# Own terms of a graph kernel's neighbour rounds computed in phase two and joined by VectorE; the last node block ahead of the pair keys

**Profiler page.** The page is one execution under the profiler, slowest core; times in us unless marked ns, Lnnn a source line. Parts: engine busy times, 40 slices in busy tenths (PEclk is TensorE's granted clock), DMA queues, the critical chain, the costliest instruction groups (busy, mean ns, idle before and its releaser), DMA issues. The chain is left out here.

```text
span 2275.3 us, 45196 instructions
## 1 busy us (share of the span) xinstructions
PE 1961.0 (86%) x13510; PEld 1233.3 (54%) x13510; DVE 1565.1 (69%) x6142; ACT 701.5 (31%) x1231; POOL 1559.2 (69%) x1623
## 2 busy tenths in 40 slices
PE   8699999999899999899687787887888888798696
PEld 5365566666566566566344444544445544444366
DVE  5576666767667677667698778777678777777532
ACT  2233333333333333333133333332233232333210
POOL 1677777777777777777677777777777777777100
PEclk9999998999999999999798788797788787888687
DMA  2333333333333333332344433343334344333455
GB/s 70 85 90 86 82 85 82 85 91 87 79 92 84 81 93 84 81 90 79 95 135 109 108 101 102 105 105 101 100 97 112 100 103 102 102 89 82 172 220 218
DMA packets 192478, 231.34 MB, mean 102 GB/s; under 512 B 101886, under 2 KB 113279, under 8 KB 190803
## 3 DMA queue, kind: packets, MB, share of 16 engines
q1 hardware_dynamic: 134114, 173.03, 22.6%
q0 software_dynamic: 51584, 52.93, 13.0%
q10 hardware_dynamic: 6528, 2.41, 0.5%
HBM read 174.99 MB, written 53.23 MB: 100 GB/s over the span
## 5 line engine op out<-in xcount | busy, mean ns | idle before, releaser
L660 POOL DMA_INDIRECT arena<-send_tab,src_all x796 | 764.7, 961 | 305.1 <-issue 246.7
L660 POOL DMA_INDIRECT more_slots<-send_tab,src_all x784 | 753.2, 961 | 239.1 <-issue 238.8
L853 ACT ACTIVATE arena<-ps_pre,packed 128x512 f32<-128x512 f32 x303 | 208.3, 687 | 846.0 <-PE ps_pre L1156 509.7
L1177 PEld LDWEIGHTS ps_seg<-arena 128*64 128x64 f32 x4848 | 290.6, 148 | 186.3 <-issue 177.6
L1700 DVE TENSOR_REDUCE var_buf<-arena 128x8 f32<-128x520 f32 x303 | 209.0, 691 | 261.8 <-ACT arena L858 261.7
L1102 PE MATMUL ps_y<-w_bd,arena 128*128 128x128 f32 x2424 | 387.7, 308 | 0.0
L1102 PEld LDWEIGHTS ps_y<-w_bd,arena 128*128 128x128 f32 x2424 | 326.0, 209 | 77.1 <-issue 77.1
L1177 PE MATMUL ps_seg<-arena 128*64 128x38 f32 x4848 | 327.0, 239 | 4.5 <-DVE agg L1731 4.5
L858 ACT ACTIVATE arena<-ps_y 128x512 f32<-128x512 f32 x303 | 180.9, 597 | 418.7 <-PE ps_y L1102 408.7
L1654 DVE TENSOR_SCALAR arena<-arena 128x500 bf16<-128x500 f16 x808 | 283.3, 355 | 34.7 <-PE ps_zt L1084 17.3
L1156 PE MATMUL ps_pre<-arena,packed 128*128 128x512 f32 x404 | 266.1, 745 | 3.0 <-ACT arena L864 3.0
(11 more groups left out here) (229 smaller groups left out, 2276.9 us busy)
## 6 DMA issues: line engine op xcount, KB each, us to landing
arena<-rel_dram SPq DMA_DIRECT2D x202, 228.0 KB
arena<-pairs_dram SPq DMA_DIRECT2D x10, 3087.5 KB, 16.2
e_dram<-arena SPq DMA_DIRECT2D x101, 256.0 KB
arena<-e_dram SPq DMA_DIRECT2D x101, 256.0 KB
pairs_dram<-arena SPq DMA_DIRECT2D x88, 237.5 KB
arena<-send_tab,src_all POOLq DMA_INDIRECT x796
more_slots<-send_tab,src_all POOLq DMA_INDIRECT x784
prw_ring<-recv_parts SPq DMA_DIRECT2D x404, 14.2 KB
```

The lines of the kernel that those rows point to most:

```text
L660: nc.gpsimd.indirect_dma_start(out=g_deep[rows_slot(p, c)][:, t, :], out_offset=None, in_=rows_tab, in_offset=bass.IndirectOffsetOnAxis(ap ...
L853: nc.scalar.activation(h_buf[i], ps_pre[i][:, :], ACT.Silu, bias=bias).then_inc(h, 1)
L1177: last = mm(ps_seg[at:at + rows, 2 * hf * WCOLS:(2 * hf + 1) * WCOLS], z, ohe_ring[u][:, t, :], start=j == 0, stop=j == J - 1)
```

**Timings so far.**

- median of 3 runs: 2277.84 us
- profiled execution, its own time: 2277.09 us
- span of its profile: 2275.3 us
- TensorE (PE) busy: 1961.0 us, 86%
- VectorE (DVE) busy: 1565.1 us, 69%
- GpSimd (POOL) busy: 1559.2 us, 69%
- ScalarE (ACT) busy: 701.5 us, 31%

**Task.**

```python
for s in range(2):
    e = e + ln(mlp([e, n[senders], n[receivers]]))
    agg = segment_sum(e, receivers)
    n = n + ln(mlp([n, agg]))
x1 = ln(x + decode(n))
h = relu(mean_of_neighbours(x1) @ W1_l + b1 + x1 @ W1_r)
y = mean_of_neighbours(h) @ W2_l + b2 + h @ W2_r
out = ln(x1 + y)
```

**Modification.** The own terms of the first round, x1 @ W1_r + b1, are computed in phase two, as two more steps of each node block, and kept in agg's rows. In the first pass VectorE adds them to the product of the means (join), and ScalarE applies the ReLU to the joined rows. W2_l and W2_r stand side by side, so one product per tile gives the rows for the second round and its own terms; VectorE adds the latter to x1, and own_rows keeps the bias alone. Between the phases VectorE makes the first two chunks' one-hots after step 4 of the last node block, and the pair keys after all its steps. Blocks 4 and 5 have 3 tiles each instead of 4 and 2. Two semaphores are merged into another one.

```diff
-TILES_OF = [4, 4, 4, 4, 4, 2, 3]
+TILES_OF = [4, 4, 4, 4, 3, 3, 3]
 FIRST_TILE = [sum(TILES_OF[:b]) for b in range(len(TILES_OF))]
-READY = [17, 33, 50, 66, 83, 91, NCH - 1]
-START = [0, 15, 31, 47, 64, 80, 89]
+READY = [17, 33, 50, 66, 79, 91, NCH - 1]
+START = [0, 15, 31, 47, 64, 76, 89]
 NB = len(TILES_OF)
...
 BATCH_TILES = [(FIRST_TILE[bs[0]], sum(TILES_OF[b] for b in bs)) for bs in BATCHES]
-STEPS = (6, 9)
+STEPS = (6, 10)
 WIPE = 2
...
           [("s_w1l", SROWS, D_SAGE), ("s_w1r", D_NODE, D_SAGE), ("eyes", SROWS, D_NODE)] +
-          [(n, D_SAGE, D_NODE) for n in ("s_w2l", "s_w2r")] +
+          [("s_w2", D_SAGE, 2 * D_NODE)] +
           [(n, 1, D_NODE) for n in ("dec_b1", "s_b2")] +
...
                                          ACT.Copy).then_inc(nb["x1f"], 1)
+                if j == 9:
+                    act.wait_ge(sg["own"], b + 1)
+                    nc.scalar.activation(own_fm[:, block_cols(b)], ps_node[0:D_SAGE, 0:w], ACT.Identity,
+                                         bias=s_b1[:, :]).then_inc(sg["held"], 1)
...
             def relu(k, b):
-                w = TILES_OF[b] * P
-                act.wait_ge(sg["pre"], k + 1)
-                nc.scalar.activation(h_fm[:, block_cols(b)], ps_pre[k % 2][0:D_SAGE, 0:w], ACT.Relu,
-                                     bias=s_b1[:, :]).then_inc(sg["h"], 1)
+                act.wait_ge(sg["joined"], k + 1)
+                nc.scalar.activation(h_fm[:, block_cols(b)], h_fm[:, block_cols(b)], ACT.Relu,
+                                     bias=zero[0:D_SAGE, :]).then_inc(sg["h"], 1)
...
                     else:
-                        pe.wait_ge(nb["x1f"], b)
+                        pe.wait_ge(sg["held"], b)
                     mm(ps_node[0:D, 0:w], w_n[p][:, :], n_fm[:, cols], start=True, stop=False)
...
                     last.then_inc(nb["x1t"], 1)
+                if j == 8:
+                    pe.wait_ge(nb["x1f"], b + 1)
+                    mm(ps_node[0:D_SAGE, 0:w], s_w1r[:, :], x1_fm[:, cols], start=True, stop=True).then_inc(sg["own"], 1)
...
                 w = TILES_OF[b] * P
-                y = ps_pre[k % 2][0:D_SAGE, 0:w]
-                pe.wait_ge(nb["x1f"], NB)
-                wait(pe, sg["h"], k - 1)
+                wait(pe, sg["joined"], k - 1)
                 pe.wait_ge(sg["aggd"], k + 1)
-                mm(y, s_w1r[:, :], x1_fm[:, block_cols(b)], start=True, stop=False)
-                mm(y, s_w1l[:, :], aggd[k % 2][:, 0:w], start=False, stop=True).then_inc(sg["pre"], 1)
+                mm(ps_pre[k % 2][0:D_SAGE, 0:w], s_w1l[:, :], aggd[k % 2][:, 0:w],
+                   start=True, stop=True).then_inc(sg["pre"], 1)
...
                     at = (FIRST_TILE[b] + j) * P
-                    last = mm(ps_y[k % 2][:, j * D_NODE:(j + 1) * D_NODE], h_fm[:, at:at + P], s_w2l[:, :],
+                    last = mm(ps_y[k % 2][:, 2 * j * D_NODE:2 * (j + 1) * D_NODE], h_fm[:, at:at + P], s_w2[:, :],
                               start=True, stop=True)
...
                    start=True, stop=False)
-                for t in range(NT):
-                    mm(ps_y[0][:, t * D_NODE:(t + 1) * D_NODE], h_fm[:, t * P:(t + 1) * P], s_w2r[:, :],
-                       start=False, stop=False)
...
                 if c == END + 1:
+                    late_one_hots(0)
+                if c == END + 4:
                     dve.wait_ge(PH[0]["rows_in"], NCH)
...
                         receivers_one_hot(1, n, 0, n)
-                    late_one_hots(0)
-                if c == END + 2:
-                    pair_keys()
...
+                if p == 1 and not g:
+                    pair_keys()
                 if g:
...
+            def join(k, b):
+                cols = block_cols(b)
+                dve.wait_ge(sg["held"], b + 1)
+                dve.wait_ge(sg["pre"], k + 1)
+                v.tensor_tensor(h_fm[:, cols], ps_pre[k % 2][0:D_SAGE, 0:TILES_OF[b] * P], own_fm[:, cols],
+                                ALU.add).then_inc(sg["joined"], 1)
+
             def keep_t2(k, b):
-                n, lo = TILES_OF[b], FIRST_TILE[b]
+                rows = slice(FIRST_TILE[b], FIRST_TILE[b] + TILES_OF[b])
+                both = ps_y[k % 2][:, 0:2 * TILES_OF[b] * D_NODE].rearrange("p (j s d) -> p j s d", s=2, d=D_NODE)
                 dve.wait_ge(sg["tab"], k + 1)
-                v.tensor_copy(t2_em[:, lo:lo + n, :], ps_y[k % 2][:, 0:n * D_NODE]
-                              .rearrange("p (j d) -> p j d", d=D_NODE)).then_inc(sg["x1"], 1)
+                v.tensor_copy(t2_em[:, rows, :], both[:, :, 0, :])
+                v.tensor_tensor(x1_em[:, rows, :], x1_em[:, rows, :], both[:, :, 1, :], ALU.add).then_inc(sg["x1"], 1)
...
                         mean_in(k, RANK[0][k])
+                    for k in ranks_at(0, n - 1):
+                        join(k, RANK[0][k])
                     for k in ranks_at(0, n - 2):
...
                         mean_in(k, k)
+                        join(k, k)
                     if k:
```

More of the change, by code:

```diff
@@ L126, in build @@
         h_fm = n_fm[0:D_SAGE, :]
+        own_fm = agg[0:D_SAGE, 0, :]
         tab_all = agg2[:, 0:NT * 2 * D].rearrange("p (t s d) -> p t s d", s=2, d=D)
@@ L150, in build @@
         eyes = W["eyes"]
-        s_w1l, s_w1r, s_b1, s_w2l, s_w2r, s_b2 = (W[n] for n in ("s_w1l", "s_w1r", "s_b1", "s_w2l", "s_w2r", "s_b2"))
+        s_w1l, s_w1r, s_b1, s_w2, s_b2 = (W[n] for n in ("s_w1l", "s_w1r", "s_b1", "s_w2", "s_b2"))
         w1_bd_all = sb("w1_bd", [P, 3, P])
@@ L277, in build @@
         ps_node = bank("ps_node")
-        st = sems("st", "packed_in x_in rows_in later_in consts ident chain rel_ready biases biasrow_in mm prepared "
+        st = sems("st", "packed_in x_in rows_in later_in consts ident chain biasrow_in mm prepared "
                         "flag_ready sent pool_set ready rows_out src_in")
-        CENTRED, DIAG, SPANS, FOLDED = 1, 2, 3, 4
+        CENTRED, DIAG, RELATIVE, SPANS, BIASES, FOLDED = 1, 2, 3, 4, 5, 6
         BASES, SPANS_TURNED, BETAS = 1, 2, 3
@@ L307, in build @@
         early = sems("early", "rows_in one_hots used")
-        sg = sems("sg", "in0 in1 in2 weighed even odd zeroed aggd pre h tab x1 rows stored parts own out_ready")
+        sg = sems("sg", "in0 in1 in2 weighed even odd zeroed aggd pre h tab x1 rows stored parts own held joined out_ready")
         s_final = sem("s_final")
@@ L466, in _ @@
             sp.dma_start(src_all[:, :], I["src_all"]).then_inc(st["src_in"], 16)
-            sp.wait_ge(st["biases"], 1)
+            sp.wait_ge(st["prepared"], BIASES)
             sp.dma_start(bias_dram.rearrange("(a s) t d -> a s t d", a=1), b1_part[:, :, :, :]).then_inc(st["sent"], 16)
@@ L471, in _ @@
                 sp.dma_start(b1_rows_all[:, :, t, :], bias_dram.rearrange("s a d -> a s d")).then_inc(st["biasrow_in"], 16)
-            sp.wait_ge(st["rel_ready"], 1)
+            sp.wait_ge(st["prepared"], RELATIVE)
             sp.dma_start(rel_dram, rel_rows.rearrange("c h e -> c (h e)")).then_inc(st["rows_out"], 16)
@@ L1400, in relative_rows @@
                     last = v.tensor_scalar(rel_rows[:, h, :], dst_rows[:, h, :], base_f[:, h:h + 1], None, ALU.subtract)
-                last.then_inc(st["rel_ready"], 1)
+                last.then_inc(st["prepared"], 1)
             def find_spans():
@@ L1466, in edge_weights @@
                 link(v.tensor_copy(b1_part[:, :, 2, :], b1_rest[:, :, :]))
-                v.nop().then_inc(st["biases"], 1)
+                v.nop().then_inc(st["prepared"], 1)
             def fold_weights():
@@ L2019, in pack @@
              "eyes": sides(np.eye(D_NODE, dtype=np.float32)), "s_w1r": w["W1_r"], "s_b1": w["sage_b1"],
-             "s_w2l": w["W2_l"], "s_w2r": w["W2_r"], "s_b2": w["sage_b2"],
+             "s_w2": np.concatenate([w["W2_l"], w["W2_r"]], axis=1), "s_b2": w["sage_b2"],
              "gam_stack": np.concatenate([w["edge_enc_g"], w["edge_blk_g"][0]]),
```

**Estimate beforehand.** It took chains of waits to bound the kernel where the change acts. Its terms, 6.3 + 7 + 3 - 3 - 2 = 11 us off 2277.8, gave a forecast of 2266.5 us, between 2258 and 2275.

**Outcome.** The edit hardly moved the run time (-0.37%).

The changed kernel takes 2269.66 us (median of 20 runs, 2265.77 to 2279.31), the kernel before 2278.96 us (median of 20). The ratio is 0.9963, 95% interval 0.9954 to 0.9973: about 8 us faster, between 6 and 10.5.

The account below looks back on a forecast made before the run.

Parts of the forecast that it names:

- The last node block ahead of the pair keys: Between the phases: taking the last node block's variance first on VectorE starts it about 6.3 us sooner, counted in full.
- the wait of 4.55 us for a transfer: VectorE's wait ahead of the one-hots at 1131.08, between the phases; the pair keys were to fall into it.
- phase two should start the whole 6.3 us earlier: Start of phase two: with the pair keys inside a 4.55 us wait, the variance's 6.3 us was to carry through.
- The last pass without its own products: Last pass: without 8.98 us of own products on TensorE, loads run nearly back to back; 7 of 9 us counted.
- The first pass, 3 us: First pass: a 1.04 us product per block goes, 6.6 us in all; transfer waits and the join leave 3 us.
- Phase two pays 3 us for the own products: Phase two: each block gains a product and a ScalarE pass; half of six 1.04 us products counted, 3 us lost.
- TensorE is 8 tenths busy there: Phase two: the ground given for counting only half of six own products of 1.04 us as cost, 3 us.
- The last block's own product and the wait for the copied terms: Behind phase two, last block: its own product and wait for the held terms cost about 2 us more, unhidden.
- The block sizes are neutral: Node blocks: the new block sizes were to neither gain nor cost time.

**Why the prediction was right in its sum, and where its terms were wrong.**

The main cause of the 8 us (0.37%, interval 0.27 to 0.46%) is the second round's own terms, which left TensorE in the last pass: with them put back alone the kernel took 2279.0 us instead of 2269.7, and the last pass 51.8 us instead of 45.0. The second cause is the order between the phases. With the old order put back alone the kernel took 2275.8 us, 0.17% more, where the intervals overlap; the traces show the gain in the passage, the stretch from phase one's last sum to phase two's first variance. The prediction was 2266.5 us with a range of 2258 to 2275, and 2269.66 lies in it; of the 11 us forecast 8 to 9 came. That the sum came so near is in part luck, for its errors go both ways. Point by point:

- **The last node block ahead of the pair keys, 6.3 us, all of it kept.** The mechanism in the passage was right and a little larger: it took 25.8 us instead of 32.8, 7.0 less (the rows that the prediction used give 6.6, from 1110.0 to 1116.63, and not 6.3), and the wait of 4.55 us for a transfer, into which the pair keys were to fall, shrank to 0.51. The step that failed is "phase two should start the whole 6.3 us earlier", taken as a gain of the whole kernel. It asked only what VectorE and TensorE wait for. GpSimd paces phase two with its gathers of sender rows: with one gather of eight left out per chunk the kernel took 2152.7 us, 117 us less. GpSimd gathers four chunks ahead. Before the change it then stood idle for 5.70 us, until TensorE had freed the first of the four slots. Afterwards that slot is free 7.3 us sooner, but GpSimd is still at its 32 early gathers, 40 us of issue, so the next chunk's first gather came 3.9 us earlier and not 7.0. That part of the gain is given back shows at chunk 11, where 3.2 of some 7 us are left; at the last gather of phase two it is some 5 us. How much of it the kernel's time keeps, the runs don't settle: 4 us by the ratios and 6 by the medians.
- **The last pass without its own products, 7 of 9 us.** Right: 6.6 us between the two traces, 6.8 us with the products put back. The reason was right too. Each weighing frees a buffer set for a load; before, the second load of the pass was issued 14.2 us after the first, after the change 3.8 us, and with the products put back 14.2 us again.
- **The first pass, 3 us.** About right in the sum, 2.6 us between the traces, but only part of it is this term's: with the first round's own terms put back the pass grew by 1.5 us, and with the old block sizes put back too by another 1.5.
- **Phase two pays 3 us for the own products.** Wrong, as far as the traces show. With these products gone phase two took 1002.4 us instead of 1001.6, in single traces; the time behind its last gather was 22.5 us instead of 22.4. "TensorE is 8 tenths busy there" was read as a loop that TensorE's work fills; it waited 97 of 600 us for gathered rows, and GpSimd's queue has no gap that a product could lengthen.
- **The last block's own product and the wait for the copied terms, 2 us.** Right in kind, too small: 27.4 us became 30.7. The own product of 1.49 us is paid twice, for the last block and for the one ahead of it, with the copy that ScalarE makes of its result ahead of the next block's first product. The granted clock is 0.50 there; in the first pass, where it was 1.00, such a product took 0.83 us.
- **The block sizes are neutral.** Not settled: with the first own terms and the sizes both put back the kernel took 2268.5 us, with the own terms alone 2271.7, and the intervals overlap. That kernel keeps only the order and the second round's own terms, and it was 0.54% faster than before (interval 0.35 to 0.73%), where the whole change brought 0.37%. So the rest of the edit may have taken some 4 us back, but these intervals overlap too.

Counted from phase one's last sum to the end, the two traces differ by 7.4 us: 7.0 less in the passage, 4.6 more in phase two, 3.3 more in the last block, 2.6 and 6.6 less in the passes, and 0.9 more at the end. Of the 4.6 us in phase two 1.4 are given back up to the last gather, which starts 5.6 us sooner instead of 7.0. From there to the last segment product the trace after takes 3.2 us more (22.4 instead of 19.2), which the prediction's sum did not have. The own products don't cause it, for without them it was 22.5 us. With the old sizes put back as well it was 20.6; that the sizes cause it is a guess from a few traces and not shown. The profiled execution of the changed kernel was no faster than that of before (2277.2 and 2277.1 us) only because it lies 7.5 us above its median, as much as its trace is late at phase one's last sum: its first sum is 5.3 us late and phase one 2.2 us longer.

The first round's own terms, a large part of the edit, brought nothing: without that move the kernel took 2271.7 us, ratio 0.9961 beside 0.9963. What the first pass saves, the last block pays.

**What to carry to other kernels.**

Before a shorter passage is counted in full, look for the engine whose queue runs through it. Here GpSimd's gathers, spaced evenly at 1.25 us with gaps marked "issue", were the pace, and the gain at the queue was bounded by its idle time (5.70 us) and not by the 7.0 us that the other engines saved. A gap marked "issue" can still be a wait: the idle time ended 0.74 us behind the product that freed a slot, in the kernel before and again with the old order put back, and the kernel's semaphores told where to look. An engine at 69% busy can be the pace, if what is left is a fixed gap behind each of its instructions; leave out one instruction per round and see whether the time falls by its whole distance. Work moved into a phase that waits for such a queue cost nothing that these traces show, and work moved to its tail, where nothing overlaps, was paid in full, here at the lower clock.

**What the runs showed of the hardware.**

A gather of 128 rows by indirect DMA kept GpSimd busy for 0.94 to 0.96 us in most cases, with 0.30 us to the next, so that one starts every 1.25 us; some 1600 of them make about 2000 of the 2275 us. In these runs a gather less was worth 1.22 us of the kernel's time by the medians and 1.26 by the ratios. The granted clock of TensorE stood near 0.81 in the middle of phase two (1300 to 1900 us) before and at 0.82 after, and at 0.88 with seven gathers a chunk, although TensorE was then busier (517 us of 600 instead of 499).
